# Three raw places, throttled weight loads, and two tiles of dots ahead of the first layers in a DLRM tower

## The edit

The raw tables have three places instead of two, and the broadcast ids four instead of three. A piece of W_top1 is loaded only when the piece two before it has arrived; its places are in plain order, and the dense rows, W_top2, the bias and w3 are loaded behind the pieces. In the list of steps the dots of tiles 0 and 1 come before layer 1 of tile 0; the turns, second layers and transposes stand in other places, with layer 2 of tile 2 ahead of the dots of tile 3. The bias of layer 2 is added on TensorE as a product with a row of ones for all tiles, instead of on DVE for three of them.

```diff
@@ -49,7 +49,7 @@
 GROUPS = [(0, 4), (4, 8), (8, 12), (12, 14), (14, 16), (16, N_GATHERED)]
 SPANS = [[(0, 16), (16, 32)]] * (TILES - 1) + [[(0, 16), (16, 24), (24, 32)]]
 SPAN_BANKS = 4
-HOT_RING, TABLE_RING, IDB_RING, GATHER_RING = 8, 2, 3, 2
+HOT_RING, TABLE_RING, RAW_RING, IDB_RING, GATHER_RING = 8, 2, 3, 4, 2
 FIRST_ONE_HOTS = 4
 WARM_UP = 25
@@ -60,7 +60,7 @@
 X_ROWS = SPARE - 1
 
 
-W_PLACES = [5, 6, 3, 4, 0, 1, 2]
+W_PLACES = [0, 1, 2, 3, 4, 5, 6]
 L1_PARTS = [(0, 1), (1, 3), (3, 5), (5, QCOLS)]
@@ -96,6 +96,12 @@
 
     def weights(c):
         return [("weights_hi", c), ("weights_lo", c)]
+
+    def layer1(t, beside):
+        for n in range(len(L1_PARTS)):
+            steps.append(("layer1", t, n))
+            for step in beside[n]:
+                take(1) if step == "take" else steps.append(step)
 
     def dots(t, beside):
@@ -107,37 +113,34 @@
 
     for i in range(N_HOT):
         steps.append(("hot", i))
-
         if i == 3:
             steps.append(("x_slot", 0))
         steps.append(("hot_slot", i))
         take(1 if i >= 1 else 0)
+
+    dots(0, [[], []])
+    steps.extend(weights(0) + weights(1))
+    take(2)
+    dots(1, [weights(2), weights(3)])
+    steps.extend(weights(4) + weights(5))
+    layer1(0, [[], [], weights(6), []])
+    steps.extend([("turn", 0)])
     take(1)
-    steps.append(("pads", 0))
-    dots(0, [weights(0) + weights(1), ["take"] + weights(2) + weights(3)])
-    steps.extend(weights(4) + weights(5) + weights(6))
+    steps.append(("layer2", 0))
+    layer1(1, [["take"], ["take"], [], []])
+    steps.append(("turn", 1))
     take(1)
-    steps.extend([("layer1", 0, 0), ("layer1", 0, 1)])
-    take(1)
-    steps.extend([("layer1", 0, 2), ("layer1", 0, 3)])
-    dots(1, [[("turn", 0), "take"], []])
-    steps.append(("layer2", 0))
-    take(1)
-    steps.extend([("layer1", 1, 0), ("layer1", 1, 1)])
-    take(1)
-    steps.extend([("layer1", 1, 2), ("layer1", 1, 3)])
-    dots(2, [[("turn", 1), "take"], []])
     steps.append(("layer2", 1))
     take(1)
-    steps.extend([("layer1", 2, 0), ("layer1", 2, 1)])
+    dots(2, [[], []])
     take(1)
-    steps.append(("layer1", 2, 2))
+    layer1(2, [[], [], ["take"], []])
+    steps.append(("turn", 2))
     take(1)
-    steps.append(("layer1", 2, 3))
-    take(2)
-    steps.append(("turn", 2))
+    steps.append(("layer2", 2))
+    take(len(transposes))
     dots(3, [[], [], []])
-    return steps + [("layer2", 2), ("last_layer1", 0), ("last_layer1", 1), ("last_turn", 0), ("last_bias", 0),
+    return steps + [("last_layer1", 0), ("last_layer1", 1), ("last_turn", 0), ("last_bias", 0),
                     ("last_turn", 1), ("last_layer2", 0), ("last_layer2", 1), ("y_rows", 0)]
@@ -164,9 +167,9 @@
 
         idx = sb("idx", [P, TILES * FEATURES], i32)
 
-        n_raw = TABLE_RING * MAX_CHUNKS * D
+        n_raw = RAW_RING * MAX_CHUNKS * D
         arrivals = sb("arrivals", [P, max(n_raw, QCOLS * H1)])
-        table_raw = arrivals[0:ROW_PARTS, 0:n_raw].rearrange("p (r n) -> p r n", r=TABLE_RING)
+        table_raw = arrivals[0:ROW_PARTS, 0:n_raw].rearrange("p (r n) -> p r n", r=RAW_RING)
         w1_raw = arrivals[:, 0:QCOLS * H1].rearrange("p (c n) -> p c n", c=QCOLS)
         hot_ids_b = sb("hot_ids_b", [ROW_PARTS, IDB_RING, B], i16)
         row_numbers = {c: sb(f"row_numbers{c}", [ROW_PARTS, c]) for c in sorted(set(CHUNKS))}
@@ -184,11 +187,10 @@
         w1_hi = sb("w1_hi", [P, QCOLS, H1], f32r)
         w1_lo = sb("w1_lo", [P, QCOLS, H1], f32r)
         w2_sb = sb("w2_sb", [P, H1 // P, H2])
-        b2_b = sb("b2_b", [P, H2])
+        b2_row = sb("b2_row", [1, H2])
         w3_b = sb("w3_b", [P, H2])
         h1 = sb("h1", [P, 2, H1])
         h1_t = sb("h1_t", [P, 2, H1])
-        h2 = sb("h2", [P, H2])
         h2_w3 = sb("h2_w3", [P, H2])
         y = sb("y", [P, TILES])
         y_rows = sb("y_rows", [TILES, P])
@@ -208,7 +210,7 @@
 
         ids_in, x_in, w2_in, b2_in, w3_in = (sem(n) for n in ("ids_in", "x_in", "w2_in", "b2_in", "w3_in"))
         hot_ids_in = [sem(f"hot_ids_in{i}") for i in range(IDB_RING)]
-        table_in = [sem(f"table_in{i}") for i in range(TABLE_RING)]
+        table_in = [sem(f"table_in{i}") for i in range(RAW_RING)]
         w1_in = [sem(f"w1_in{c}") for c in range(QCOLS)]
         x_rows_in = sem("x_rows_in")
         n_groups = len(GROUPS)
@@ -228,7 +230,7 @@
         moved_dve, moved_act = sem("moved_dve"), sem("moved_act")
         pairs_hi_done, pairs_lo_done = sem("pairs_hi_done"), sem("pairs_lo_done")
         h1_full, h1_done, h1t_full, h1t_done = sem("h1_full"), sem("h1_done"), sem("h1t_full"), sem("h1t_done")
-        h2_full, h2_done, y_done = sem("h2_full"), sem("h2_done"), sem("y_done")
+        h2_full, y_done = sem("h2_full"), sem("y_done")
         one_done = sem("one_done")
         y_turned, y_rows_done = sem("y_turned"), sem("y_rows_done")
@@ -292,37 +294,42 @@
                 sp.dma_start(hot_ids_b[:, i % IDB_RING, :],
                              hot_ids[i:i + 1, :].partition_broadcast(ROW_PARTS).rearrange("p o b -> p (o b)")
                              ).then_inc(hot_ids_in[i % IDB_RING], 16)
-                if i >= TABLE_RING:
-                    sp.wait_ge(table_lo_done, tables_split(i - TABLE_RING + 1))
+                if i >= RAW_RING:
+                    sp.wait_ge(table_lo_done, tables_split(i - RAW_RING + 1))
+                elif i >= TABLE_RING:
+                    sp.wait_ge(table_in[0], 32)
                 n = CHUNKS[i] * D
                 src = tables[ONE_HOT[i]].rearrange("(p c) d -> p (c d)", p=ROW_PARTS)
 
                 for lo, hi in ((0, 112), (112, ROW_PARTS)):
-                    sp.dma_start(table_raw[lo:hi, i % TABLE_RING, 0:n], src[lo:hi, :]
-                                 ).then_inc(table_in[i % TABLE_RING], 16)
-
-            for i in range(TABLE_RING):
+                    sp.dma_start(table_raw[lo:hi, i % RAW_RING, 0:n], src[lo:hi, :]
+                                 ).then_inc(table_in[i % RAW_RING], 16)
+
+            for i in range(N_HOT):
                 load_hot(i)
-            sp.dma_start(x_t[:], dense_t).then_inc(x_in, 16)
-            for i in range(TABLE_RING, N_HOT):
-                load_hot(i)
+                if i == TABLE_RING:
+                    sp.dma_start(x_t[:], dense_t).then_inc(x_in, 16)
 
             def load_weights(chunks):
+
                 for c in chunks:
+                    if c >= 2:
+                        sp.wait_ge(w1_in[c - 2], 16)
                     sp.dma_start(w1_raw[:, W_PLACES[c], :], w_pairs[:, c * H1:(c + 1) * H1]).then_inc(w1_in[c], 16)
 
-            sp.wait_ge(table_in[(N_HOT - 1) % TABLE_RING], 32 * ((N_HOT - 1) // TABLE_RING + 1))
+            sp.wait_ge(table_in[(N_HOT - 1) % RAW_RING], 32 * ((N_HOT - 1) // RAW_RING + 1))
+            sp.wait_ge(table_lo_done, tables_split(N_HOT - 2))
             load_weights([0, 1])
+            sp.wait_ge(table_lo_done, tables_split(N_HOT - 1))
+            load_weights([2, 3, 4])
+            sp.wait_ge(table_lo_done, tables_split(N_HOT))
+            load_weights([5, 6])
             for q in range(QUADS):
                 sp.dma_start(pairs[(q + 1) * QUAD - SPARE:(q + 1) * QUAD], x_rows[q]).then_inc(x_rows_in, 16)
-            sp.wait_ge(table_lo_done, tables_split(N_HOT - 1))
-            load_weights([2, 3])
-            sp.wait_ge(table_lo_done, tables_split(N_HOT))
-            load_weights([4, 5, 6])
+            sp.wait_ge(w1_in[QCOLS - 1], 16)
             sp.dma_start(w2_sb[:], w2.rearrange("(c p) n -> p c n", p=P)).then_inc(w2_in, 16)
-            sp.dma_start(b2_b[:], b2.partition_broadcast(P).rearrange("p o n -> p (o n)")).then_inc(b2_in, 16)
+            sp.dma_start(b2_row[:], b2).then_inc(b2_in, 16)
             sp.dma_start(w3_b[:], w3.partition_broadcast(P).rearrange("p o n -> p (o n)")).then_inc(w3_in, 16)
-
             sp.wait_ge(y_rows_done, 1)
             sp.dma_start(out.rearrange("(t p) o -> t (p o)", p=P), y_rows[:]).then_inc(y_out, 16)
             sp.wait_ge(y_out, 16)
@@ -354,11 +361,11 @@
         def _(act):
             def split_table(i):
 
-                act.wait_ge(table_in[i % TABLE_RING], 32 * (i // TABLE_RING + 1))
+                act.wait_ge(table_in[i % RAW_RING], 32 * (i // RAW_RING + 1))
                 if i >= TABLE_RING:
                     act.wait_ge(hot_used, hot_before[i - TABLE_RING + 1])
                 for lo, hi in table_parts(i):
-                    act.activation(table_hi[:, i % TABLE_RING, lo:hi], table_raw[:, i % TABLE_RING, lo:hi],
+                    act.activation(table_hi[:, i % TABLE_RING, lo:hi], table_raw[:, i % RAW_RING, lo:hi],
                                    ACT.Copy).then_inc(table_hi_done, 1)
 
             def last_one_hot(i):
@@ -452,10 +459,11 @@
                     dve.wait_ge(hot_used, hot_before[i - TABLE_RING + 1])
                 for n, (lo, hi) in enumerate(table_parts(i)):
                     dve.wait_ge(table_hi_done, tables_split(i) + n + 1)
```

(25 more changed lines are left out.)

## The computation

```python
e = jnp.stack([tbl_0[ids[:, 0]], ..., tbl_25[ids[:, 25]]], axis=1)      # 512 x 26 x 128
combined = jnp.concatenate([e, r_dense_x[:, None, :]], axis=1)          # 27 slots
interact = jnp.einsum('bfd,bgd->bfg', combined, combined)
z = interact[:, TRIU_I, TRIU_J]                                         # 351 pairs
h = jnp.concatenate([z, r_dense_x], axis=1)                             # 479
h = jnp.maximum(h @ W_top1 + b_top1, 0.0)                               # 512
h = jnp.maximum(h @ W_top2 + b_top2, 0.0)                               # 256
y = h @ W_top3                                                          # 512 x 1
```

## The kernel as it stood

| | |
|---|---|
| time, median of 3 runs | 132.44 us (131.88 to 132.49) |
| the profiled execution, its time and its span | 133.56 us, span 131.7 us |
| busy share PE, DVE, ACT, POOL | 77%, 55%, 55%, 57% |
| mean granted clock of TensorE | 0.922 |
| last one-hot product ends | 56.2 us |
| dots of tile 0, 1, 2, 3 start | 61.3, 80.8, 94.1, 108.75 us |
| dots of tile 2 end, its layer 1 starts | 98.61, 101.72 us |
| last gather issued by POOL, and its end there | 96.45, 97.4 us |

### Profiler output for the unedited kernel

How to read it: one execution, slowest core, us unless ns; L and a number is a source line. 1 busy time by engine, 2 the same in 40 slices (tenths; PEclk the granted TensorE clock), 3 DMA queues, 4 the chain that set the end, 5 groups by cost and what they waited for, 6 DMA issues and landing times.

```text
span 131.7 us, 3462 instructions
## 1 busy us (share of the span) xinstructions
PE 100.8 (77%) x1426; PEld 80.2 (61%) x1426; DVE 72.6 (55%) x186; ACT 72.8 (55%) x161; POOL 75.1 (57%) x76
## 2 busy tenths in 40 slices
PE   4939949989869697915244799879988983479992
PEld 4927728658648475814243477758766863368980
DVE  0284959977966969300546840786078502876022
ACT  4253369699578777441538931785178440882110
POOL 4778887788887988777787878777740000000000
PEclk9985999999999999996867779999999999955999
DMA  4899857768777639999941212122120000000000
GB/s 60 184 268 223 198 154 169 140 200 194 115 226 170 183 98 215 116 86 303 305 132 42 60 45 60 45 65 60 45 60 5 0 0 5 7 0 7 0 0 1
DMA packets 6916, 13.98 MB, mean 106 GB/s; under 512 B 1742, under 2 KB 3639, under 8 KB 6876
## 3 DMA queue, kind: packets, MB, share of 16 engines
q1 hardware_dynamic: 4724, 9.30, 29.9%
q0 software_dynamic: 2176, 4.46, 15.4%
HBM read 13.75 MB, written 0.00 MB: 104 GB/s over the span
## 4 chain that ended last, share of the span: by engine, by line
PE 35%; POOL 28%; issue 15%; DMA 11%; DVE 7%; ACT 3%; ACTq 0%
POOL gathered L348 28%; PE dot_span L604 9%; DMA gathered<-tbl,idx 9%; DVE pairs L281 6%; PE h_bank L545 5%; PE h_bank L549 5%; PE h_bank L546 5%; PE ht_bank L649 3%; PE slot_bank L584 2%; DMA idx<-ids 1%; PE ht_bank L662 1%; PE ht_bank L630 1%; ACT w_hi L432 1%; ACT pairs_hi L427 1%; PE slot_bank L549 1%
## 5 line engine op out<-in xcount | busy, mean ns | idle before, releaser
L348 POOL DMA_INDIRECT gathered<-tbl,idx x68 | 74.2, 1091 | 21.5 <-issue 20.1
L281 DVE COPY pairs<-dot_span 26x112 f32<-26x112 f32 (+1 forms) x72 | 18.2, 253 | 26.3 <-PE dot_span L604 25.3
L471 DVE TENSOR_SCALAR one_hot<-hot_ids_b,row_numbers 125x512 fp32r<-125x512 int16 x67 | 27.4, 480 | 5.8 <-DMA hot_ids_b<-hot_ids 5.8
L417 ACT ACTIVATE pairs<-dot_span 26x112 f32<-26x112 f32 (+1 forms) x72 | 17.8, 247 | 12.2 <-PE dot_span L604 11.4
L604 PE MATMUL dot_span<-combined_t 128*26 128x26 f32 x1024 | 13.6, 200 | 9.9 <-issue 9.7
L569 PE MATMUL h_bank<-one_hot,table_hi 125*128 125x512 f32 x42 | 18.1, 432 | 4.0 <-DVE table_lo L455 2.2
L604 PEld LDWEIGHTS dot_span<-combined_t 128*26 128x26 f32 x1024 | 11.7, 112 | 12.7 <-issue 12.1
L571 PE MATMUL h_bank<-one_hot,table_lo 125*128 125x512 f32 x42 | 17.4, 414 | 0.0
L569 PE MATMUL ht_bank<-one_hot,table_hi 125*128 125x512 f32 x34 | 14.0, 411 | 4.3 <-ACT one_hot L378 4.3
L410 ACT ACTIVATE combined_t<-slot_bank 128x512 f32<-128x512 f32 (+2 forms) x24 | 11.8, 510 | 9.4 <-PE slot_bank L584 9.3
L455 DVE TENSOR_TENSOR table_lo<-arrivals,table_hi 125x1024 fp32r<-125x1024 f32 (+2 forms) x10 | 11.6, 1171 | 9.7 <-ACT table_hi L361 7.3
(11 more groups left out here) (56 smaller groups left out, 115.2 us busy)
## 6 DMA issues: line engine op xcount, KB each, us to landing
arrivals<-tbl SPq DMA_DIRECT2D x7, 448.0 KB
arrivals<-w_pairs SPq DMA_DIRECT2D x7, 256.0 KB, 11.7
hot_ids_b<-hot_ids SPq DMA_DIRECT2D x9, 125.0 KB
arrivals<-tbl SPq DMA_DIRECT2D x2, 560.0 KB
gathered<-tbl,idx POOLq DMA_INDIRECT x68, 4.6
w_sb<-w SPq DMA_DIRECT2D x1, 512.0 KB, 16.6
arrivals<-tbl SPq DMA_DIRECT2D x7, 52.0 KB
pairs<-x_rows SPq DMA_DIRECT2D x4, 84.0 KB
```

The lines of the kernel that those rows point to most:

```text
L281: last = copy(pairs[q * QUAD:q * QUAD + COLS, t, :, j * QUAD + k0:j * QUAD + k1], src)
L348: pool.indirect_dma_start(gathered[:, t % GATHER_RING, n, :], None, tables[GATHERED[n]], bass.IndirectOffsetOnAxis(ap=idx[:, at:at + 1], a ...
L417: move_dots(lambda d, a: act.activation(d, a, ACT.Copy), i, m, (2, 3)).then_inc(moved_act, 1)
L471: dve.tensor_scalar(one_hot[:, n % HOT_RING, :], hot_ids_b[:, i % IDB_RING, :], row_numbers[CHUNKS[i]][:, c:c + 1], None, ALU.is_equal).th ...
```

## Measured

Change in run time: +12.3%.

The kernel after took 148.75 us (median of 4 runs, 147.83 to 152.34) against 132.16 us for the kernel before (131.81 to 132.49): a ratio of 1.123, 95% interval 1.116 to 1.130. The profiled execution took 148.5 us, with a span of 146.7 us against 131.7.

What follows compares the result with a forecast made beforehand. It took the one-hot stage to feed TensorE up to about 57 us, and TensorE with ACT and DVE steps to set the pace from 80.8 us. Sum: 132.4 + 4 - 2, near 134; predicted 133.8 us, range 128.8 to 138.0.

Steps and rivals of the forecast that it cites:

- a later start of tile 3's dots: Ahead of tile 3's dots: with nothing to fill the gaps, they start near 113 us, some 4 us later.
- the third raw place gains 2.5 us: Hot stage: fetching one table earlier saves 2.5 of ACT's 6.0 us of waits; tile 0's dots start near 54.8, not 61.3.
- an earlier start is kept: Layer 1 of tile 0: ends near 78 us, or 79.5 if part of the 4.16 us instruction stall stays; before 80.8.
- The chain of copies and weight pieces: ACT and DVE before tile 0's layer 1 ends: both tiles' spans, pair splits, seven weight pieces; about 23 us from hot stage.
- tile 3's dots start 33 us after layer 1 of tile 0: Stretch before tile 3's dots: 26.5 us of TensorE work plus unfilled gaps, 33 us against 27.9 before.
- a stall that the prediction named: Spans standing back to back: may add an instruction stall of 1 to 2 us.
- the tail gains about 2 us: After tile 3's dots: losing the second layer gains about 1 us; the tail's own stalls may shrink by another 1 us.
- The strongest way to the other side: Stalls go with lighter DMA load, hot stage gains 4 us, 4.09 and 4.16 us kept: 129 us; no separate chance.

## Looking back

### Why the prediction was wrong

It said slower, 133.8 us against the 132.44 us known then; it is slower by 16.6 us (148.75 against 132.16). The direction was right, and so was the mechanism, a later start of tile 3's dots because nothing fills the gaps any more; two sizes were far off. The instruction gap inside tile 0's dots, put at a part of 4.16 us, took 9.58 us; and the stretch from tile 0's first layer to tile 3's dots, put at 33 us, took 38.2 us. So tile 3's dots, expected near 113 us, started at 126.12 us.

**The main cause is the order of the steps.** With the order alone changed and the old loads kept, the kernel took 148.3 us beside 133.05 us for the kernel before; with all new loads and the old order it took 134.9 us, a ratio of 1.011 (0.989 to 1.033). Before, one tile went from first layer to first layer in 13.3 us, because the waits for copies (`h`, the turned `h`, the pairs) had the next tile's dots or transposes under them. In the new order most of these products stand right behind the copy that they need. From the second half of tile 0's dots to the start of tile 3's dots the kernel after takes 59.1 us and the kernel before 41.2; in that stretch TensorE is idle for 16.4 us against 5.4, so 11.0 of the 17.9 us are waits. The rest is busy time (42.7 against 35.8 us): a second layer that stood behind this stretch before, the bias products, and a lower clock. Waits of TensorE from 88 to 126.2 us in the kernel after (line waited for, us in total, times, longest):

```profile
PE h_bank L546 <- ACT pairs_hi L434: 2.2, 1, 2.2
PE ht_bank L631 <- ACT h L445: 2.1, 3, 0.7
PE dot_span L605 <- issue: 1.8, 1, 1.8
PE ht_bank L651 <- DVE h_t L506: 1.4, 3, 0.6
PE dot_span L605 <- ACT combined_t L417: 1.2, 2, 0.7
...
```

and from 81 to 108.8 us in the kernel before:

```profile
PE ht_bank L649 <- DVE h_t L502: 0.8, 2, 0.5
PE h_bank L545 <- ACT pairs_hi L427: 0.7, 2, 0.5
...
```

Over all lines that is 9.0 us of waits in 38.2 us where there were 2.6 in 27.8, and each is small: no single one looks like a cause. Ahead of these stretches, up to the end of tile 0's first layer, it is 7.5 us against 2.6, with 4.2 us for one copy that stands behind others in ACT's list and 2.6 us for the low parts of weight pieces.

**Step: the third raw place gains 2.5 us and the dots of tile 0 no longer wait for a gather, so they start near 54.8 us.** Right in the main: they started at 55.31 instead of 61.30. The wait for the gather is gone, ACT waited 3.5 us for tables instead of 6.0, and the last one-hot product ended 2.1 us earlier (54.07 against 56.18).

**Step: an earlier start is kept, with only a part of the old 4.16 us instruction gap on top.** Wrong, and the largest error of the sum. The gap grew to 9.58 us and ate the earlier start, so nothing was gained to set against the order's loss. The chain of copies and weight pieces up to the end of tile 0's first layer, put at about 23 us from the end of the hot stage, was sized well, by an estimate from the rows: with no gap the second half of tile 0's dots would have started near 57.5 us, and the 20.9 us measured from there to the end of its layer 1 give 78.4, where 78 was said. But it began at 67.05 us, so this layer ended at 87.9 us and not near 79.5. In the profiles of both kernels and of six variants with the order or the loads changed, the second half of these dots started between 64.15 and 67.58 us, with the first half starting anywhere from 54.9 to 64.5 us. An earlier start was worth up to 3.4 us and in the kernel after 0.5. The DMA records of the kernel after, from 58 to 62 us and from 62 to 66 us (queue, packets, MB, share of the 16 engines), show when the instructions came:

```profile
q1 hardware_dynamic: 228, 0.29, 98.6%
```

```profile
q1 hardware_dynamic: 309, 0.29, 35.0%
q8 instruction: 1, 0.02, 1.7%
```

In the first stretch there is no instruction packet, and the packets of SyncE's queue take 98.6% of the engines' time for 0.29 MB (with the gathers' 14.2% that is more than the whole, so some packets overlap); in the second comes one. That packet has 16,384 bytes and ended at 65.6 us, 1.4 us before TensorE went on. In each of the eight profiles the second half starts 1.4 to 1.6 us after the end of such a packet. So the gap is a wait for instructions.

What delays them was not found. With W_top2 loaded late the gap was 5.74 us, and with the dense rows early too the second half started at 65.21 us; neither brought it sooner than 64.15 us, its start in a variant with both loads in their places. The traces hint at the dense rows: in the two variants with W_top2 late and the rows in their place, the instruction packet started 0.4 and 1.0 us after the last of the rows' 24 packets of 14,336 bytes had ended (61.56 after 61.19, 63.55 after 62.59). In the five profiles with W_top2 in its place too it was 1.5 to 5.7 us. That the rows hold the fetch, and then W_top2, fits this but is not shown.

The Trainium skill, page "Runtime: NRT & Kernel Launch", section "Instruction fetch mechanics", says that instructions are fetched in blocks of 16 KiB, 256 instructions, and that the cost of crossing a block is mostly hidden. The trace agrees on the block: the packets have 16,384 bytes, and between two gaps in tile 3's dots of the kernel before stand 127 products and as many weight loads. It does not agree on the hiding: gaps of 1.98 and 2.83 us stood there with 5 to 7 GB/s on the queues, and 9.58 us here.

**Step: tile 3's dots start 33 us after layer 1 of tile 0.** Too short: it took 38.2 us. The sum was 26.5 us of TensorE work, about 1 us for each of three turns and 2.5 us after tile 2's dots, which is 32 us and not 33. Two of its terms were too small. TensorE was busy for 29.4 us there, 2.9 more than counted. The clock, counted as full, can account for that by itself: over this stretch the granted clock is 0.91, where it was 1.00 from 80.8 to 108.75 us of the kernel before, and 0.09 of 38.1 us is 3.4 us (an estimate). And it was idle for 8.7 us where 5.5 were counted; 1.76 us of that are the gap in tile 2's dots, which stand back to back, a stall that the prediction named (1 to 2 us) but did not add. The slip of 1 us in the sum hid a part of this. The bias products, 0.67 us for each of three tiles, were not named; they are in the busy time.

From 98 to 103 us, 111.4 to 113.8 us and 121.0 to 124.4 us of the kernel after (length, busy time and count by engine, then the granted clock):

```profile
98.00:103.00 5.00, 3.75 (x19) 2.52 (x18) 0.69 (x1) 1.00 (x2) 1.15 (x2) 1.00 0.11 26
111.40:113.80 2.40, 2.40 (x6) 1.92 (x7) 1.16 (x3) 1.14 (x3) 0.00 (x0) 0.50 0.00 0
121.00:124.40 3.40, 3.40 (x9) 2.58 (x9) 0.00 (x0) 0.00 (x0) 0.00 (x0) 0.50 0.00 0
```

After the waits behind tile 2's dots the granted clock is 0.50, the lower level of 1.2 GHz, and it is so again for the second layer of tile 2, behind the waits for `h` and its turn: 3.7 us instead of 2.0 for the same eight products at full clock. Tiles 0 and 1 wait no less for `h` and its turn, and behind these waits the eight products took 1.99 us. Which products run slow differs between profiles: in four variants with the new steps the second layer of tile 2 took 2.0 us, but its first layer had a granted clock of 0.65 to 0.70 on average, where it had 0.79 in the kernel after and 1.00 before. Before, the second layer of tile 2 ran at the lower clock too, but behind tile 3's dots and under their copies, where it cost little. The Trainium skill, page "TensorE: Matmul & The Clock Gate", Part 1, says that the throttled state is the default and that activity releases it. The trace fits: the products right behind the waits ran at 0.50 though TensorE was busy without a break, and from 114.31 us on they took 0.39 to 0.40 us each again instead of 0.63.

**Step: the tail gains about 2 us, with layer 2 of tile 2 gone from it.** Right: 20.6 us from tile 3's dots to the end instead of 22.95, a gain of 2.4 us.

**Tile 1's dots ahead of both first layers**, named in the change, are the smaller part. With them alone put back the kernel took 142.4 us (ratio to before 1.074, 1.049 to 1.099), and in the trace only 1.1 us of this came from their place. The stage up to the end of tile 0's first layer became 6.0 us shorter, and tile 1's stage grew by 5.2 us. The long stages of tile 2 (19.75 us against 13.3) and up to tile 3's dots (7.9 against 1.2) come from the steps behind: dots of tile 2 with nothing between them and their layer, and turn, layer 2 and transposes one after the other ahead of tile 3's dots. Those steps were not put back alone; that they hold the rest is read from the stages of these runs.

**The strongest way to the other side**, that the gaps go with a lighter DMA load, did not happen: fewer bytes moved from 58 to 62 us, at 85 GB/s against 232, but the packets' share of the DMA engines' time was no smaller (1.13 against 1.00).

### What to carry to other kernels

When TensorE, ACT and DVE walk one list of steps, put between a product and the copy it depends on whatever other tile's work is ready; the order of the steps alone, with the same work, cost 15.2 us of 133 here. Before an earlier start is counted as a gain, look at what ended the next wait: here another thing, the instructions, let TensorE go on only at 64 to 67.6 us whatever the start. And where a chain gets many short waits, do not take the full clock for granted: here it fell from 1.00 to 0.91 on average.

### What the runs showed of the hardware

- A gap "issue" of tile 0's dots, a run of 256 small products, is a wait for instructions: TensorE went on 1.4 to 1.6 us after the end of an instruction packet of 16,384 bytes. The gap was 0.77 to 9.58 us in eight kernels, and with the queues nearly empty still up to 2.86 us in the dots of tiles 2 and 3.
- The DMA engines' time can be full at little bandwidth: the packets of SyncE's queue took 98.6% of it for 0.29 MB in 4 us, 85 GB/s with the gathers (58 to 62 us of the kernel after), where 237 GB/s flowed at a share of 76% from 50 to 54 us. In the kernel after the dense rows' packets of 14,336 bytes took 2.2 us each (median).
- The dense rows, 0.34 MB in four transfers, held up a table load by 4.8 us when issued in the hot stage, more than the 3.5 us for which ACT waited for all nine tables in the kernel after.
- A bias as a product with a row of ones (1 x 128 by 1 x 256 in f32) took 0.67 us on TensorE (two instructions), and the addition on DVE that it replaced 0.42 us.
